# Mixture-of-experts stage: from 18 blocks of 384 places to 8 positions of 256 + 256 + 128 places that share a weight ring

### What does this kernel compute?

```python
xn = layernorm(x)                               # x: 2 x 8192 x 1024
q = xn @ w_dec; p = softmax(mask(q @ xn.T))     # strictly causal
s = tanh(concat(xn, p @ xn) @ w_out.T + b_out)
logits = xn @ Wg.T                              # 8 experts
topk_logits, topk_idx = top_k(logits, 2)        # gates = softmax of the two
h = gelu(xn @ W1[e] + b1[e])                    # W1[e]: 1024 x 4096, fp32 in memory
o = h @ W2[e] + b2[e]                           # W2[e]: 4096 x 1024
y = sum of gate * o over the token's two experts
out = x + s * silu(y)
```

### What does the change do?

Every expert now has one position of three tiles: two of 256 places (a pair of 128 each) and one of 128, 8 x 640 = 5120 places in all. A weight chunk is gathered once for the first tile of the position (22 ring buffers); tile 1 uses it 3 chunks later, tile 2 another 3 later. Before each of those, a further gather into the same buffer is issued: its indices are out of bounds, so that no row is to be moved, where the tile belongs to the same expert as the one before, and they name another expert's rows where an overfull expert's tokens were put into an unused tile. W2 chunks now hold 512 output columns of four row groups, and results leave PSUM in two halves. The transposed loads of the first two positions are issued two units before attention ends; the ring's buffers lie where attention's accumulators become free, so that they too are filled during attention. The router's arithmetic that finds places and owners is longer (some 60 VectorE operations) and stands after the transposes of the first key tiles, ahead of the first softmax; the scatter of tokens, and the normalising of key tile 28, wait for it.

```diff
-BT = 384
-NB = (2 * TQ - NE) // BT + NE
-NSLOT = NB * BT
-RING = 24
-NPC = 32
+NSLOT = 5120
+NCH = 32
+NALL = NE * NCH
+RING = 22
+LAG = 3
+SUB = [(256, 2), (256, 2), (128, 1)]
...
             for u in range(NU):
+                if u == NU - 2:
+                    sp.wait_ge(t_pv, NU - 2)
+                    sp.wait_ge(o_sc, 32 * 16)
+                    load_xg(0)
+                    load_xg(1)
...
+            def weights(m, i):
+                p, k = divmod(m, NCH)
+                j = (p * 3 + i) * 16 + k % 16
                 g.indirect_dma_start(
+                    out=ring[m % RING], out_offset=None, in_=d_w1 if k < 16 else d_w2,
+                    in_offset=bass.IndirectOffsetOnAxis(ap=widx[:, j:j + 1], axis=0),
+                    bounds_check=last_w, oob_is_err=False).then_inc(l_w[m % RING], 16)
+            def used(m, i):
+                p, k = divmod(m, NCH)
+                if k < 16:
+                    g.wait_ge(t_h[i], p * 16 + k + 1)
+                else:
+                    g.wait_ge(t_w[i], p * 16 + k - 15)
+            for m in range(RING):
+                if 4 <= m < 18:
+                    g.wait_ge(v_cn, m - 3)
+                elif m == 18:
+                    g.wait_ge(a_xn, 80)
+                weights(m, 0)
+            for n in range(NALL + 2 * LAG):
+                if n < NALL:
+                    used(n, 0)
+                    weights(n, 1)
+                if 0 <= n - LAG < NALL:
+                    used(n - LAG, 1)
+                    weights(n - LAG, 2)
+                if 0 <= n - 2 * LAG < NALL - RING:
+                    used(n - 2 * LAG, 2)
+                    weights(n - 2 * LAG + RING, 0)
...
+            def first(m, i):
...
+                if m:
+                    t.wait_ge(a_h[i], 2 * (p * 16 + k))
+                for o in range(2):
+                    for fc in range(8):
...
+                        x = t.matmul(HB[i][:, o * n:(o + 1) * n],
+                                     ring[m % RING][:, fc * 256 + o * 128:fc * 256 + (o + 1) * 128], rhs,
+                                     start=(fc == 0), stop=(fc == 7))
+                x.then_inc(t_h[i], 1)
+            def second(m, i):
+                p, k = divmod(m, NCH)
+                n, nt = SUB[i]
+                half, c = divmod(k - 16, 8)
+                t.wait_ge(a_h[i], p * 32 + 4 * c + 4)
+                if c == 0 and (p or half):
+                    t.wait_ge(v_o[i], nt * (2 * p + half))
+                for o in range(4):
+                    ich = 4 * c + o
+                    for q in range(nt):
+                        x = t.matmul(psO[i][q], h_sb[i][:, ich * n + q * 128:ich * n + (q + 1) * 128],
+                                     ring[m % RING][:, o * 512:(o + 1) * 512], start=(ich == 0), stop=(ich == 31))
+                x.then_inc(t_w[i], 1)
+            for n in range(NALL + 2 * LAG):
+                for i in range(3):
+                    m = n - i * LAG
+                    if 0 <= m < NALL:
+                        t.wait_ge(l_w[m % RING], 16 * (3 * (m // RING) + i + 1))
+                        if m % NCH < 16:
+                            first(m, i)
+                        else:
+                            second(m, i)
...
+            xb3 = xb.rearrange("p (e s) -> p e s", s=3)
+            xi3 = xi.rearrange("p (e s) -> p e s", s=3)
...
+            step(v.memset(xi, 0.0))
+            step(v.tensor_tensor(xi3[:, :, 1:3], xb3[:, :, 1:3], xb3[:, :, 0:2], ALU.is_equal))
+            step(v.tensor_scalar_mul(xi, xi, 65536.0))
+            step(v.scalar_tensor_tensor(xi, xb, 2048.0, xi, ALU.mult, ALU.add))
...
+            f3 = far[:, 0:3840].rearrange("p (n q) -> p n q", q=40)
+            step(v.tensor_tensor(f3, rank.unsqueeze(1).to_broadcast([128, 96, 40]),
+                                 want.unsqueeze(2).to_broadcast([128, 96, 40]), ALU.is_equal))
+            step(v.tensor_tensor(f3, f3, q40.unsqueeze(1).to_broadcast([128, 96, 40]), ALU.mult))
+            step(v.reduce_sum(base[:, 0:96], f3, axis=AX.X))
...
+            s3 = far[:, 0:2048].rearrange("p (n k) -> p n k", k=16)
...
+            for p in range(NE):
+                for half in range(2):
+                    for i in range(3):
+                        v.wait_ge(t_w[i], p * 16 + 8 * (half + 1))
+                        for q in range(SUB[i][1]):
+                            n = 2 * i + q
...
+                            v.tensor_copy(ost[n][:, half * 512:(half + 1) * 512], psO[i][q]).then_inc(v_o[i], 1)
```

More of the change, by code:

```diff
@@ L128, in build_nc @@
         xn_tm = part(rC, 32 * KB, 32 * KB, BF16)
[L129 to L134, removed]
+        ost = [part(rC, 56 * KB + i * 2 * KB, 2 * KB, BF16) for i in range(4)] + [pbuf[:, 0:1024]]
+        h_sb = [part(rD, 20 * KB, 16 * KB, BF16), part(rD, 36 * KB, 16 * KB, BF16), part(rD, 52 * KB, 8 * KB, BF16)]
+        xg = [part(rD, i * 10 * KB, 8 * KB, BF16) for i in range(2)]
+        xc = [part(rD, i * 10 * KB + 8 * KB, 2 * KB, BF16) for i in range(2)]
+        f_x = [part(rD, 0, 4 * KB, F32), part(rC, 0, 4 * KB, F32)]
+        f_xT = [part(rD, 4 * KB, 2 * KB, BF16), part(rC, 4 * KB, 2 * KB, BF16)]
+        f_ctx = [part(rD, 6 * KB, 2 * KB, BF16), part(rC, 6 * KB, 2 * KB, BF16)]
         kfm = [part(rD, i * 16 * KB, 8 * KB, BF16) for i in range(4)]
@@ L141, in build_nc @@
         xst1 = [part(rA, 16 * KB + i * 4 * KB, 4 * KB, F32) for i in range(4)]
-        ring = [part(rA, i * 4 * KB, 4 * KB, BF16) for i in range(8)]
-        ring += [part(rD, i * 4 * KB, 4 * KB, BF16) for i in range(16)]
+        ring = [part(rA, i * 4 * KB, 4 * KB, BF16) for i in range(4)]
+        ring += [part(rC, i * 4 * KB, 4 * KB, BF16) for i in range(14)]
+        ring += [part(rA, 16 * KB + i * 4 * KB, 4 * KB, BF16) for i in range(4)]
+        far = part(rC, 0, 16 * KB, F32)
         f_o1 = [part(rA, i * 2 * KB, 2 * KB, BF16) for i in range(2)]
@@ L156, in build_nc @@
         pidx, pcol = cf[:, 8:24], cf[:, 1:2]
-        thr, bnum = cf[:, 24:24 + NTHR], cf[:, 40:40 + NB]
-        cf_r = part(rD, 60 * KB, KB, F32)
-        rst, tie = cf_r[:, 0:128], cf_r[:, 128:256]
+        thr = cf[:, 24:40]
+        cf_r = part(rD, 60 * KB, 2 * KB, F32)
+        rst, tie, own_jt = cf_r[:, 0:128], cf_r[:, 128:256], cf_r[:, 256:384]
+        e32, j16, j12 = cf_r[:, 384:392], cf_r[:, 392:408], cf_r[:, 408:420]
+        own40, i4, q40 = cf_r[:, 420:460], cf_r[:, 460:464], cf_r[:, 464:504]
         def xst(i):
@@ L179, in build_nc @@
         o_fill, o_sc, o_sp, o_gT, o_ctx = (sem(n) for n in ("o_fill", "o_sc", "o_sp", "o_gT", "o_ctx"))
-        o_os = [sem(f"o_os{i}") for i in range(6)]
+        o_os = [sem(f"o_os{i}") for i in range(5)]
         o_y = [sem("o_y0"), sem("o_y1")]
@@ L184, in build_nc @@
         t_s, t_p, t_pv = sem("t_s"), sem("t_p"), sem("t_pv")
-        t_h, t_w, t_o = sem("t_h"), sem("t_w"), sem("t_o")
+        t_h, t_w = [sem(f"t_h{i}") for i in range(3)], [sem(f"t_w{i}") for i in range(3)]
         t_cT, t_out, t_yb = sem("t_cT"), sem("t_out"), sem("t_yb")
@@ L191, in build_nc @@
         v_nm, v_cx, v_cn = sem("v_nm"), sem("v_cx"), sem("v_cn")
-        v_o, v_cT, v_y, v_out = sem("v_o"), sem("v_cT"), sem("v_y"), sem("v_out")
+        v_cT, v_y, v_out = sem("v_cT"), sem("v_y"), sem("v_out")
+        v_o, a_h = [sem(f"v_o{i}") for i in range(3)], [sem(f"a_h{i}") for i in range(3)]
         a_step, a_xn, a_q, a_ge = sem("a_step"), sem("a_xn"), sem("a_q"), sem("a_ge")
-        a_e, a_p, a_h, a_ta, a_si = sem("a_e"), sem("a_p"), sem("a_h"), sem("a_ta"), sem("a_si")
+        a_e, a_p, a_ta, a_si = sem("a_e"), sem("a_p"), sem("a_ta"), sem("a_si")
         block = e(nc.Block())
@@ L214, in _ @@
                 sp.dma_start(out=masks[:, i * 512:(i + 1) * 512], in_=d_mask[i]).then_inc(l_c, 16)
-            sp.dma_start(out=cf_r, in_=d_cf[:, 64:320]).then_inc(l_c, 16)
+            sp.dma_start(out=cf_r, in_=d_cf[:, 64:576]).then_inc(l_c, 16)
+            xs3 = d_xs.rearrange("(p r) d -> p r d", p=128)
+            sp.wait_ge(v_zero, 1)
             for i in range(4, 16):
                 load_x(i)
[L219 to L228, removed]
+                if i >= 6:
+                    r = 4 * (i - 6)
+                    sp.dma_start(out=xs3[:, r:r + 4, :],
+                                 in_=zero[:, :].unsqueeze(1).to_broadcast([128, 4, 1024])).then_inc(o_fill, 16)
+            for i in range(16, 24):
+                load_x(i)
             sp.wait_ge(v_xT, 16)
@@ L232, in _, with load_xg @@
             sp.dma_start(out=d_gT, in_=gT_st[0:8, :]).then_inc(o_gT, 16)
+            def load_xg(p):
+                if p >= 2:
+                    for i in range(3):
+                        sp.wait_ge(t_h[i], 16 * (p - 1))
+                sp.dma_start_transpose(out=xg[p % 2].rearrange("p (c n) -> p c n", c=8),
+                                       in_=d_xs[p * 512:(p + 1) * 512, :]).then_inc(l_xg[p % 2], 16)
+                sp.dma_start_transpose(out=xc[p % 2].rearrange("p (c n) -> p c n", c=8),
```

(225 more changed lines are left out.)

70 lines of the change are left out of this document (24 added, 46 removed).

### What did one profiled run look like?

The page is one execution under the profiler, slowest core; times in us unless marked ns, Lnnn a source line. Parts: engine busy times, 40 slices in busy tenths (PEclk is TensorE's granted clock), DMA queues, the critical chain, the costliest instruction groups (busy, mean ns, idle before and its releaser), DMA issues.

```text
span 3138.5 us, 33892 instructions; the slowest of 8 cores (3091.7 to 3138.5 us)
## 1 busy us (share of the span) xinstructions
PE 2401.5 (77%) x12530; PEld 1147.8 (37%) x12530; DVE 562.0 (18%) x859; ACT 704.6 (22%) x1236; POOL 674.2 (21%) x689
## 2 busy tenths in 40 slices
PE   4669988887269888888888888888888888855445
PEld 2334444443135433433443343334334433422112
DVE  4334555566100000000000000000000000012122
ACT  5323444445022112211221121112112211200001
POOL 0210000000224333333333333233333323110000
PEclk9789999999689999999999999999999999976777
DMA  7940110122699999999999999999999999932222
GB/s 194 316 114 14 61 48 31 58 78 78 103 155 176 171 168 175 176 172 173 173 177 169 174 172 177 169 174 174 176 169 174 175 175 184 174 101 80 87 89 79
DMA packets 187196, 446.17 MB, mean 142 GB/s; under 512 B 70888, under 2 KB 71688, under 8 KB 186912
## 3 DMA queue, kind: packets, MB, share of 16 engines
q0 software_dynamic: 92304, 325.43, 61.4%
q1 hardware_dynamic: 94736, 118.57, 15.5%
HBM read 684.59 MB, written 53.51 MB: 235 GB/s over the span
## 4 chain that ended last, share of the span: by engine, by line
PE 67%; another core or an unknown queue 9%; issue 7%; DVE 7%; ACT 5%; DMA 4%; SPq 1%; DVEq 0%; ACTq 0%
PE psS L505 17%; PE psT L489 13%; PE psK L489 12%; PE psX L505 8%; PE psS L426 5%; PE psS L551 4%; PE psX L452 4%; DMA rC<-ctx_own 2%; DVE lsum L701 2%; ACT rD L813 2%; DVE stats L577 1%; DVE stats L576 1%; DMA y<-rC 1%; PE psK L370 1%
## 5 line engine op out<-in xcount | busy, mean ns | idle before, releaser
L505 PE MATMUL psS<-rD,rC 128*128 128x512 bf16 x1536 | 394.7, 379 | 88.8 <-DMA rD<-W2r,widx 86.1
L867 ACT ACTIVATE rC<-psT,b1s 128x384 bf16<-128x384 f32 x288 | 167.1, 580 | 1282.5 <-PE psT L489 1281.7
L756 DVE CAST rC<-psS 128x1024 bf16<-128x1024 f32 x36 | 42.4, 1220 | 1893.9 <-PE psS L505 1893.9
L489 PE MATMUL psT<-rC,rD 128*128 128x384 bf16 x1536 | 283.9, 328 | 117.9 <-DMA rD<-W1r,widx 95.6
L489 PE MATMUL psK<-rC,rD 128*128 128x384 bf16 x1536 | 283.2, 328 | 1.5 <-ACT rC L867 1.5
L333 POOL DMA_INDIRECT rD<-W2r,widx x192 | 192.4, 1002 | 427.9 <-PE psK L489 211.1
L426 PE MATMUL psS<-rD,rB 128*128 128x512 bf16 x1088 | 272.1, 396 | 15.8 <-issue 14.7
L333 POOL DMA_INDIRECT rD<-W1r,widx x192 | 192.4, 1002 | 396.2 <-PE psK L489 186.7
L333 POOL DMA_INDIRECT rA<-W1r,widx x96 | 96.2, 1002 | 827.4 <-PE psX L452 637.5
L452 PE MATMUL psX<-rD,ptb 128*128 128x512 bf16 x1088 | 252.1, 385 | 14.6 <-ACT ptb L848 14.1
L505 PEld LDWEIGHTS psS<-rD,rC 128*128 128x128 bf16 x1536 | 138.9, 97 | 305.7 <-issue 163.7
(11 more groups left out here) (129 smaller groups left out, 1925.9 us busy)
## 6 DMA issues: line engine op xcount, KB each, us to landing
rA<-xk SPq DMA_DIRECT2D x56, 512.0 KB, 3.8
x_sorted<-cnb SPq DMA_DIRECT2D x6, 2304.0 KB, 18.6
o_sorted<-rC SPq DMA_DIRECT2D x54, 256.0 KB
rD<-xq SPq DMA_DIRECT2D x16, 512.0 KB, 4.2
rC<-xq SPq DMA_DIRECT2D x16, 512.0 KB, 3.8
y<-rC SPq DMA_DIRECT2D x16, 512.0 KB, 2.6
rD<-xk SPq DMA_DIRECT2D x8, 512.0 KB, 18.2
xT_own<-rA SPq DMA_DIRECT2D x1, 4096.0 KB
```

Of the source, the lines that this page charges most:

```text
L489: x = t.matmul(HB[ich % 2][:, 0:BT], ring[n % RING][:, fc * 256 + (ich % 2) * 128: fc * 256 + (ich % 2 + 1) * 128], xg[b % 2][:, fc * BT:( ...
L505: x = t.matmul(psO[k][:, dh * 512:(dh + 1) * 512], h_sb[:, ich * BT + k * 128: ich * BT + (k + 1) * 128], ring[n % RING][:, (ich % 2) * 10 ...
L756: v.tensor_copy(ost[n % 6], psO[k]).then_inc(v_o, 1)
L867: s.activation(h_sb[:, ich * BT:(ich + 1) * BT], HB[ich % 2][:, 0:BT], AF.Gelu, bias=b1s[:, (b % 2) * 32 + ich:(b % 2) * 32 + ich + 1]).th ...
```

### How long did it take before?

| | |
|---|---|
| time, median of 3 (lowest to highest) | 3139.91 us (3136.15 to 3159.53) |
| the profiled execution, its span (slowest core, core 7) | 3138.5 us |
| spans of the 8 cores | 3091.7 to 3138.5 us |
| busy PE / PEld / DVE / ACT / POOL | 2401.5 / 1147.8 / 562.0 / 704.6 / 674.2 us |
| gathers of weights: DMA queue q0 | 325.43 MB, 61.4% of 16 engines' span |
| chain that ended last | PE 67%, other 9%, issue 7%, DVE 7%, ACT 5%, DMA 4% |

### Did it help?

Run time went down by 18.8%.

The kernel takes 2558.36 us (median of 6 runs, 2532.11 to 2693.44) against 3149.72 us for the kernel before (6 runs); the ratio is 0.8116, 95% interval 0.806 to 0.8172. It is 591 us faster, and about 113 us above the time forecast.

The account below looks back on a forecast made before the run. With weight DMA relieved, TensorE was taken to bound the expert stage at about 1215 us. 3139.9 - 75.6 - 1885 + 25 + 25 + 1215 = 2444 us; predicted 2445 us, range 2370 to 2570.

Parts of the forecast that it names:

- Weights arriving by DMA set the pace before: Old expert stage: DMA full at 173 GB/s; 576 chunks at about 3.03 us make 1745 us, near the stage's 1885 us.
- Few or no overwrites: Expert positions: tokens average 512 per expert, which two pairs hold with 128 places to spare, so 256 full chunks, 776 us.
- The bound moves to TensorE, 1215 us, and 768 gathers at 1.0 us lie within that: New expert stage: matmuls sum to 1194 us, about 1215 with bubbles; GpSimd's issuing of 768 gathers, 770 us, fits within.
- The price of a 128-column matmul: Expert stage on TensorE: each costs no less than the 97 ns weight load; 2048 of them make 199 us.
- The way into the stage: Before the expert stage: 25 us left of the 75.6 us token wait, plus 25 us for longer routing on VectorE.
- The last stage: After the expert stage: taken as unchanged, 375 us; not a separate term in the forecast's sum.
- The other side: Gathers with all indices out of bounds still cost DMA 3.03 us: 768 take 2327 us, kernel about 3555; slower given 0.04.

Follow-up runs that it names:

- the gathers set aside: Changed kernel with its 512 empty gathers issued at the same points into five spare buffers, TensorE waiting for none, ring of 18 buffers instead of 22: 2567.55 us.

### Why the forecast of 2445 us was right in direction and 113 us low

The main cause of the gain is that a weight chunk is moved once for all tokens of an expert: 256 full gathers instead of 576. The old layout with half of its chunks left empty took 2769.0 us, 387 us less than the kernel before, run beside it (3156 us), so fewer chunks are the larger part. The new layout with all of its 768 gathers full took 3680.9 us, 525 us more than the kernel before, so the layout gains nothing without fewer chunks. The rest, down to 2558.4 us, goes with fewer places (5120 for 6912) and the earlier start, less what the empty gathers cost; these were not measured apart.

The time lies inside the range of 2370 to 2570 us, by 12 us, and in part by luck: the empty gathers, taken as free, cost about 150 us, and a price for 128-column matmuls that was 84 us too high made up for some of it.

- **"Weights arriving by DMA set the pace before."** Shown. With half the chunks, the old stage fell from 1885 to 1501 us and TensorE was busy 500 of 500 us.
- **"Few or no overwrites."** Shown. Counted from the inputs, no expert has over 564 tokens on any core, and the gather queue moved 158.03 MB, as much as with the gathers of tiles 1 and 2 left out (157.74 MB; a chunk is 0.52 MB).
- **"The bound moves to TensorE, 1215 us, and 768 gathers at 1.0 us lie within that."** This is the step that failed. On cores 4 to 7 the stage took about what was forecast (1167 us on core 4), but on cores 0 to 3, which set the time, up to 1324 us. The 512 empty gathers were priced as GpSimd time that hides behind TensorE. They are not free: without them the kernel took 2403.7 us, about 150 us less, and cores 0 to 3 fell from 2513 to 2379 us. Issuing them where TensorE does not wait for them left the time at 2567.6 us, and putting a GpSimd fill of the same length (955 ns for 990 ns) in their place took 2425.7 us. So it is their load as DMA that held up cores 0 to 3, not TensorE's wait for them, and GpSimd's time only for some 20 us: an empty gather moves no bytes, but it put 144 packets into the queue, as many as a full one. The delay shows in late starts for which the trace names no releaser, 267 to 494 us of ScalarE's waits on cores 0 to 3 from 1000 to 1900 us, and none on any core without the gathers or with the fills. Which part of the load does it stays open. GpSimd's row could not show it: the mean is 990 ns whether two thirds of the gathers are empty or none is (989 ns). The Trainium skill, Perfetto Trace Analysis, section "DMA Instruction — SWDGE (GPSIMD)", says that the profiler ends such an instruction when its descriptors are written, not when data has moved; the trace agrees, as these two means are the same.
- **The price of a 128-column matmul.** The forecast took the 97 ns of a weight load as the least. Sixteen took 0.89 us, 56 ns each, each with a weight load of its own, so that the 97 ns of a load did not set the pace. That term was 2048 x 41 ns = 84 us too high and hid part of the miss. With it, 4096 x 109 + 2048 x 56 + 2560 x 216 ns = 1114 us, and core 4 took 53 us more. The Trainium skill, TensorE: Matmul & The Clock Gate, section "Back-to-back issue gap", has about 81 ns sustained for 128 columns and 131 ns for 512, and for a single one 56 and 216 ns; here runs of 16 and of 8 matmuls kept 56 and 216 ns, so the trace differs from the sustained pair, and the measurement decides.
- **The way into the stage.** The forecast left 25 us of the 75.6 us wait for the first tokens; nothing was left. It added 25 us for the longer routing; on core 3 the stage began at 867 us where 854 had been forecast, 13 us late although the wait had gone: at the token scatters and the first gathers its engines nearly stood still (9.8 us of matmuls from 200 to 250 us, 47.6 on core 4, whose stage began at 822 us).
- **The last stage** was taken as unchanged, 375 us; it took 373.
- **The other side,** an empty gather costing the DMA the 3.03 us of a full one, did not come. The queue's share of the 16 engines' time is 38.7% of 2564 us with and 38.7% of 2404 us without the 512 empty ones: 62 us, 0.12 us each.

On core 3 the way to the stage, the stage and the last stage took 867 + 1324 + 373 = 2564 us; the forecast had 854 + 1215 + 375.

### What carries over to other kernels?

Where gathers of weights fill the DMA, the tokens that share a weight should meet it while it is resident; but count what then binds, for on cores 4 to 7 the gain ended at TensorE's columns (1167 us on core 4, of which the columns are 1114). An "optional" transfer that moves nothing is still an instruction, and here 144 packets: price it by leaving it out once, and if the data seldom needs it, branch around it or gather it in larger pieces (neither was tried here). And look at all cores: the page of a core from the other die would have shown nothing of the lag.

### What did the runs show of the hardware that was not expected?

- With 512 empty gathers in a stage of 1167 us (core 4) to 1324 us (core 3), ScalarE and GpSimd started late on cores 0 to 3 (in the stretch shown, some 4 us after the matmuls they waited for), in the changed kernel and again with the gathers set aside; on cores 4 to 7 such waits of ScalarE came to 6 us at most. With the 512 full, over a longer stage, no such wait shows. Something like it goes with the token scatters and the first gathers, from 200 to 250 us. Before the change a stall there fell on cores 4 to 7 in one trace (from 150 to 200 us core 7 had 23.3 us of matmuls and core 0 had 40.9), and on cores 0 to 3 in the trace of the same kernel with half of its chunks left empty (core 3 had 16.7, core 7 had 43.6). So the kernel does not fix the die of that stall, and why it chooses one is open; in the changed kernel and in all runs made from it that were traced it fell on cores 0 to 3.
- The page's "HBM read" is a nominal figure here: 886.15 MB both with 512 gathers empty and with all full, though q0 moved 158 MB in one and 426 MB in the other; without the empty gathers it is 349.28 MB. It counts what was asked for; the queue rows count what moved.
